# One-hot planes for a counting matmul: runs of two edges instead of four

## What was changed

`RUN`, the number of neighbouring edges that lie together in a plane, goes from 4 to 2. The buffer of planes is laid out as (set, block of `RUN` edges, half, plane, edge of the block), all bf16. A plane write so has inner pieces of `RUN` elements (4 bytes instead of 8), 256 x `RUN` bytes apart (512 instead of 1024). A counting matmul takes one edge of a block: its 128 columns lie 2 x `RUN` bytes apart (4 instead of 8), in the stationary and in the moving operand. Number of instructions, elements and bytes stay.

```diff
-RUN = 4
+RUN = 2
 assert OP * HC == OC and OP % RUN == 0
```

## The computation

```python
x = x + conv_ref(ln_c(x), W, b)          # sim = relu(xn^T xn)^2 per image; out = sim @ (W x + b)
t = to_tokens(x)                         # 4096 tokens of 128
h = (ln_t(t) @ W_gat).reshape(M, HEADS, EXPERTS)
e = leaky_relu(a_src[src] + a_dst[dst])  # over the edges and one loop per token
alpha = softmax of e over the edges of one dst
scores = layernorm(segment_sum(h[src] * alpha, dst)).mean over heads
w = softmax(top 2 of scores)
t = t + sum over experts of w * (gelu(ln_t(t) @ W1 + b1) @ W2 + b2)
```

## Where the time went without the edit

| | before |
|---|---|
| median of 3 runs | 417.36 us (417.14 to 417.82) |
| profiled execution | 418.4 us, its span 416.4 us |
| PE busy | 374.6 us (90%) |
| PEld busy | 256.1 us (61%) |
| DVE busy | 327.3 us (79%) |
| ACT busy | 214.7 us (52%) |
| POOL busy | 215.6 us (52%) |

### One profiled run, no edit

How to read it: one execution, slowest core, us unless ns; L and a number is a source line. 1 busy time by engine, 2 the same in 40 slices (tenths; PEclk the granted TensorE clock), 3 DMA queues, 4 the chain that set the end, 5 groups by cost and what they waited for, 6 DMA issues and landing times.

```text
span 416.4 us, 6622 instructions
## 1 busy us (share of the span) xinstructions
PE 374.6 (90%) x2018; PEld 256.1 (61%) x2018; DVE 327.3 (79%) x1385; ACT 214.7 (52%) x418; POOL 215.6 (52%) x251
## 2 busy tenths in 40 slices
PE   4879999979994999797899999999995989996996
PEld 2735466537562565344598589567963746663996
DVE  0799999999915999977923998995935688849887
ACT  3565777853763676454201451344125275763980
POOL 3203162726322141201577777777877777789820
PEclk9898999995998899789989999999996899997899
DMA  6920000000091000002111100110112001200014
GB/s 249 395 82 2 1 2 1 2 2 1 9 133 20 2 1 0 2 0 28 11 8 10 9 9 9 8 9 9 9 8 11 9 7 8 9 7 0 0 39 166
DMA packets 14473, 13.36 MB, mean 32 GB/s; under 512 B 8667, under 2 KB 12515, under 8 KB 14054
## 3 DMA queue, kind: packets, MB, share of 16 engines
q1 hardware_dynamic: 10342, 11.64, 10.1%
q0 software_dynamic: 4096, 1.32, 5.1%
HBM read 10.42 MB, written 2.52 MB: 31 GB/s over the span
## 4 chain that ended last, share of the span: by engine, by line
DVE 35%; POOL 31%; PE 14%; issue 11%; DMA 5%; ACT 2%; SPq 1%; POOLq 0%; DVEq 0%; ACTq 0%
POOL G L581 31%; DVE work L1095 6%; DVE work L1091 6%; PE bank L813 6%; DVE work L1037 5%; DVE work L1033 5%; DMA work<-cold_d 3%; DVE half_k L1033 2%; DVE work L1151 2%; PE bank L743 2%; DVE work L1252 1%; DVE work L1284 1%; PE bank L631 1%; PE bank L699 1%; PE bank L639 1%
## 5 line engine op out<-in xcount | busy, mean ns | idle before, releaser
L581 POOL DMA_INDIRECT G<-feat_d,slot_s x128 | 132.6, 1036 | 46.7 <-issue 38.7
L928 ACT ACTIVATE hid<-bank,b_sb 128x512 f32<-128x512 f32 x64 | 43.0, 691 | 93.6 <-PE bank L687 93.6
L687 PE MATMUL bank<-xc,w_sb 128*128 128x512 f32 (+1 forms) x128 | 64.0, 628 | 7.8 <-ACT hid L928 7.8
L743 PE MATMUL bank<-work 128*128 128x512 f32 x128 | 69.5, 627 | 1.6 <-ACT work L897 0.7
L699 PEld LDWEIGHTS bank<-w_sb,hid 128*128 128x128 f32 x512 | 63.1, 199 | 10.9 <-issue 10.0
L699 PE MATMUL bank<-w_sb,hid 128*128 128x128 f32 x512 | 64.6, 284 | 0.0
L892 ACT ACTIVATE work<-bank 128x512 f32<-128x512 f32 x64 | 38.4, 602 | 24.1 <-PE bank L735 23.3
L709 PE MATMUL bank<-work 128*128 128x128 bf16 x396 | 47.4, 298 | 3.0 <-DVE work L1258 3.0
L709 PEld LDWEIGHTS bank<-work 128*128 128x128 bf16 x396 | 46.0, 117 | 3.9 <-DVE work L1258 3.2
L1252 DVE TENSOR_SCALAR work<-lo_b 128x264 bf16<-128x264 bf16 x192 | 30.6, 245 | 15.5 <-PE bank L709 14.8
L687 PEld LDWEIGHTS bank<-xc,w_sb 128*128 128x128 f32 x128 | 22.5, 199 | 31.1 <-ACT hid L928 18.3
(11 more groups left out here) (216 smaller groups left out, 597.2 us busy)
## 6 DMA issues: line engine op xcount, KB each, us to landing
work<-in_L_ffn_edge_index SPq DMA_DIRECT2D x2, 2048.0 KB, 12.2
x_sb<-in_x SPq DMA_DIRECT2D x4, 512.0 KB, 15.6
G<-feat_d,slot_s POOLq DMA_INDIRECT x128, 2.8
out<-x_sb SPq DMA_DIRECT2D x8, 256.0 KB, 2.2
work<-cold_d SPq DMA_DIRECT2D x8, 192.0 KB, 8.5
w_sb<-in_L_ffn_W SPq DMA_DIRECT2D x1, 512.0 KB
w_sb<-in_L_ffn_W SPq DMA_DIRECT2D x2, 256.0 KB
feat_d<-F SPq DMA_DIRECT2D x1, 280.0 KB, 6.3
```

Of the source, the lines that this page charges most:

```text
L581: pool.indirect_dma_start(out=G[:, g * S + i, :], out_offset=None, in_=feat_d[:, :], in_offset=bass.IndirectOffsetOnAxis(ap=slot_s[:, g, i ...
L687: mm(bank[f][:, :], w1_sb[:, e, f * P:(f + 1) * P], xc[:, bass.ds(j * CH, CH)], start=True, stop=True).then_inc(s_hid, 1)
L743: mm(bank[B_OUT + k2 % 2][:, :], tT[:, b * MT + m2, :], sim2[:, (i - LAG) % 4, :], start=(m2 == 0), stop=(m2 == MT - 1)).then_inc(s_out, 1)
L928: A(hid[:, e % 2, f, :], bank[f][:, :], ACT.Gelu, bias=b1_sb[:, e, f:f + 1]).then_inc(s_gelu, 1)
```

## On the chip

Slower: a run takes 2.3% more time than it did.

The changed kernel takes 426.0 us (median of 4 runs, 424.73 to 428.05) against 417.25 us before (median of 4 runs by now, 413.56 to 417.82): a ratio of 1.0227, 95% interval 1.0181 to 1.0273, so 1.8 to 2.7% slower.

The account below looks back on a forecast made before the run. The prediction took POOL's gathers to bound the kernel from 201 us on; 1.9 us of plane writes on the path and an end moved by 2 to 3 us were together put at +3.6 us, 421.0 us, range 417.3 to 430.0.

Parts of the forecast that it names:

- counting does not quicken: Planes and counts: each round's planes and count stand in line, PE comes some 16 us late, about 5 to 8 us reach the end.
- The gathers hold the end: From 201 us on: POOL's 128 back-to-back gathers take 51% of the stretch from 160 us; 352 plane writes run beside them.
- What runs beside the gathers leaves them as long as they are: POOL's gathers: 352 plane writes and three counting stretches run beside them; no lengthening of the gathers was forecast.
- A plane costs 60 ns more: DVE's plane writes: +60 ns each, 1.9 us for the 32 on the path, 7.7 us per round of 128.
- Counting may fall to about 70 ns a pair: PE's counting stretches: denser columns may bring 119 ns a pair to some 70 ns, 9 us a stretch.
- DVE pays its longer rounds out of its waits: DVE's rounds: 7.7 us more each, roughly paid from waits of 14.8, 12.3 and 6.1 us; the end moves 2 to 3 us.
- The way to the other side: PE's last experts: unchanged plane cost and halved counting shrink 7.8 us of waits for ACT, to about 416.0 us; faster 0.08.

## Afterwards

### Why the prediction was right in its direction, and what it missed

The main cause of the slower time: DVE's one-hot planes, written in 4-byte instead of 8-byte pieces, lengthen each of POOL's gathers that runs beside them from about 0.95 to 1.11 us, and the chain of 128 gathers sets the end. The chain grew by 5.4 us (171.33 to 176.76 us from first to last). With the 4-byte pieces alone, and PE reading as before, it was 175.91 us and the kernel 1.3% slower; with the denser reads alone it was 170.02 us and the time did not move (ratio 0.9977, 0.9924 to 1.0030).

The forecast was 421.0 us, in a range of 417.3 to 430.0, with 0.78 on slower. The time fell inside at 426.0, but the loss was 8.75 us where 3.6 were forecast, and more than half of it came by a cost that the forecast did not have. That the time still fell into the range is in part luck: the range reached so high for a case in which counting does not quicken, and counting did quicken. Its steps:

- *The gathers hold the end, and most planes and all counts run beside them.* Right, and it kept the change from gaining: 51.1% of the chain from 160 us is still gathers. With a quarter of the gathers left out in both, the changed kernel is some 2.9% faster than the kernel before. The saving on counting is real, and the gathers hide it.
- *What runs beside the gathers leaves them as long as they are.* This was taken for granted, and it is the step that failed. The 256 planes of rounds 1 and 2 were charged to DVE's spare time only; their larger price was paid by POOL, on the path. The trace before had a hint: gathers there range from 0.94 to 1.71 us. While DVE waits for a count (214 to 225 us) each takes 0.94 or 0.95 us, in DVE's attention step after it (248 to 262 us) up to 1.56 us, so their length already went with what DVE did.
- *A plane costs 60 ns more.* Too much: 64 planes went from 10.13 to 11.30 us, 18 ns each. The estimate was made from mean durations, which rose by 107 ns (245 to 352); but planes overlap on DVE, and the step from one to the next is the price. So the 32 planes ahead of the features grew by 0.75 us instead of 1.9 us (5.84 to 6.59), and the rounds by 2.2 to 2.5 us instead of 7.7.
- *Counting may fall to about 70 ns a pair, 9 us a stretch.* Right: 59 ns and 7.74 us at the granted clock of 1.00, 79 ns and 10.41 us in the stretch with 0.79.
- *If counting does not quicken, PE comes some 16 us late out of the counts and 5 to 8 us reach the end.* It did quicken; the run with the 4-byte writes alone made the other case. It lost 1.3%, some 5.6 us, but not in this way: PE was out of the last count at 304.01 us, against 303.65 in the kernel before, and the loss was in the gathers (175.91 us).
- *DVE pays its longer rounds out of its waits.* Right: the wait for the last count (6.1 us) is gone and that for the other counts fell from 14.8 to 8.7 us. DVE waited 26.0 instead of 12.3 us for gathers.
- *The way to the other side: unchanged planes and halved counting give at most 1.4 us, since the gathers hold the end.* The run with the denser reads alone was this case, and it showed no gain (ratio 0.9977).

On the pieces, the Trainium skill, "Vector Engine (DVE) Microarchitecture Reference", section "Measured stream behaviour on trn2", says that a port streams at its full rate only while consecutive elements come in runs of at least two adjacent 4-byte words; the page has this from streams of 32-bit elements. The trace agrees in sign: one-word pieces cost 177 ns a plane, two-word pieces 158. On the neighbour, the Trainium skill, "Advanced Engine Details and Errata", section "Mode Summary", says that the second Vector SBUF port is shared with GPSIMD, and that GPSIMD instructions and Vector instructions in a two-port mode interfere with or block each other. The trace agrees that planes and gathers meet (1.11 us against 0.94), but with 8-byte pieces most gathers beside planes are as short as any (0.94 us), so sharing alone does not tell the difference. That a port is where they meet was not shown; no run here looked at one. Nor was the length of the pieces told apart from their spacing, 512 instead of 1024 bytes, which changed with it.

What stays open: of the 9.7 us between the two profiled spans, 5.4 are the gathers, 0.6 the tail, and 3.7 a later first gather. Of those 3.7, 0.6 are the 32 longer planes ahead of the features, and 3.1 are there at the first plane (182.13 against 179.04 us), ahead of any instruction that was changed. That start moves from execution to execution: in the kernel before with a quarter of the gathers left out, the same up to there, it is 183.01 us. So the 3.1 us are not shown to belong to the change. The parts of the change alone lost 1.3% (all writes) and 1.0% (rounds 1 and 2), less than the 2.3% of the whole. Whether the whole costs more than its lengthened gathers, or its few executions all began late, these runs do not settle.

### What to carry to other kernels

Before an engine's work is called free because it runs beside the critical engine, look at how long the critical instructions are with and without that neighbour: a change of an access pattern off the path can be paid on the path. Price back-to-back instructions by the step from one to the next, not by their mean duration. And where a long chain on one engine holds the end, time saved elsewhere is worth nothing until that chain is shortened: here a change that loses 2.3% gains some 2.9% once a quarter of the gathers is gone.

### What the runs showed of the hardware

- A weight load and a matmul of 128 bf16 columns take 119 ns a pair with columns 8 bytes apart and 59 ns with columns 4 bytes apart (at a granted clock of 1.00; both operands at once, which of the two counts was not tried). The Trainium skill, "SBUF — State Buffer", section "Door 1: The DMA port swizzle (why `[64,N]` ≈ `[32,N]`)", lets two hits on a 16-byte line keep the full bandwidth, which would make 8 bytes free for bf16. Here they were not, and the measurement decides.
- The pair 8 bytes apart did not follow the granted clock: before, the count in the stretch with 0.89 took 15.85 us, the one with 1.00 took 15.76 us. The trace of the first has 19 matmuls between 211 and 213 us, at 0.50, and 20 between 217 and 219 us, at 1.00. The pair 4 bytes apart does: 10.41 us at 0.79, 7.74 us at 1.00, with 21 matmuls between 216 and 218 us, at 0.50, and 39 between 220 and 222 us, at 1.00.
- An indirect gather (128 rows) keeps POOL busy for 0.94 us while DVE waits, for mostly 0.94 us beside bf16 planes in 8-byte pieces (means of 0.98 and 0.94 us in two rounds), and for 1.11 us beside the same planes in 4-byte pieces; what PE reads at the time made no difference (1.11 us with its columns 8 bytes apart too, 0.94 us with 8-byte planes and columns 4 bytes apart).
